# Three constant transfers instead of two, first products two pairs ahead over three PSUM banks, and unread products around the encoder

## The chip, the cores and the metric

The kernel runs on one core of a Trainium2 chip. Its time is the device time of one execution in microseconds. Three executions of the kernel before took 1256.59, 1257.31 and 1257.52 us, so the median is 1257.31 us. The engines are named as the profile names them: PE is TensorE, PEld its loading of weights, DVE VectorE, ACT ScalarE, POOL GpSimd, SP SyncE. SPq and ACTq rows are the issues of DMAs by SP and ACT.

## The reference, cut to what matters

`x` is [32 batch rows, 32 channels, 512]. Four blocks follow one another. The change is in the first of them and where it meets the second.

```python
# 1. encoder: per batch row b, with the weights of its session
xm  = x * (arange(32) < channel_counts[b])[:, None]
h   = gelu(einsum('bct,bch->bht', xm, W_sess[session_ids]) + b_sess[session_ids])   # 64 hidden
out = (einsum('bht,hs->bst', h, W2) + b2) * (arange(512) < seq_lens[b])             # 32 channels
# 2. attention slot: down to 128, gelu, two passes of a bidirectional state-space layer, up to 512
xmid = gelu(out @ w_down.T + b_down)
h = hydra(hydra(xmid))        # projections, causal convolution, decays, products, norm
x = x + (out + (mix of xmid and h) @ w_up.T + b_up)
# 3. attention with a paged cache: q, k, v projections, RMS norm, rotary angles, softmax over 544 keys
# 4. a memory block: top 8 of 128 slots, softmax, gate; added to x
```

The output is [32, 32, 512] in float32.

## The kernel before, in words

Every engine runs a program written out by hand, and semaphores order them. There is no planner; the order of the instructions in the file is the order on the engine.

**The encoder.** The 32 batch rows are 16 pairs. One pair fills 64 partitions (two times 32 channels) of `xc[:, p, :]`, and its weights stand in `wgat[:, p, :]`, a 64x128 block-diagonal tile with one 32x64 session matrix per batch row. `first_layer(p)` (L1628) is one float32 product of 512 columns; it appears in the profile as two MATMUL records. It writes PSUM bank `p % 2`, ACT applies Gelu with a bias into `hbuf[:, p % 4, :]` (L772), and `second_layer(p)` (L1635) multiplies that by `w2` into half of bank 2 or 3. Two pairs are a group, so there are 8 groups `g` of 128 rows. DVE adds the bias and applies the length mask (`masked_output`, L1178, with `maskg` from POOL, L613), PE turns the result in four 128x128 transposes into bank `4 + g % 2` (`turn_output`, L1643), ACT copies it to `condT` (`channel_major`, L761), and PE multiplies it by `w_down` in four accumulating products (`down`, L1651). POOL adds `condT` to `x2T` (L619). After four groups ACT applies Gelu to half of the down projection (`middle`, L756) and then takes two sines for the rotary angles, with a table load before and after (L783, L784).

**The order on PE.** One loop over `g` issues first_layer(2g+1), second_layer(2g), turn_output(g-1), first_layer(2g+2), second_layer(2g+1), down(g-1). first_layer(0) stands ahead of the loop. In group 0 three products that turn columns of constants stand where `down` would (L1676, L1678). first_layer(p) waits for the Gelu of p-2, as the two banks ask.

**The order on SP.** SP issues the DMAs of the encoder: `ints`, the head of the packed constants `pka` (115 KB), the first quarter of `x`, and four of the eight gathers of session matrices of that quarter (ACT issues the other four; `gather`, L412). It then waits until all of that quarter has landed (L440), issues `pkb` (identity and a counting row, 320 KB) and the rest of `pka` (1381 KB), and then for each of the quarters 1 to 3 two transfers of `x` and eight gathers. After that come `x2T`, a table of page numbers, two weight tiles, and a loop that reads and bounds-checks 32 times 16 page numbers (L463); two further weight tiles are issued behind that loop.

**The order on DVE.** It masks the first quarter of the session weights (`mask_weights`, L1156), waits for the rest of `pka` (L1163), builds three column tiles (L1165) and small constants, and then works through mask_weights(1), masked_output(0), the angles, masked_output(1), mask_weights(2) and so on.

**The hydra block** is a loop of two passes. It starts when DVE has copied `xmid` to `u` (L1247). PE's first products in it are L1689 (B and C columns), L1693 (step widths), L1698 and L1704 (a convolution); the product L1720 waits for decays that DVE makes at L1309.

Of the kernel before, what the change touches and what calls it, by code (L numbers as in the profile page):

```python
# [14 lines left out]
F16 = mybir.dt.float16  # L15
# [7 lines left out]
P = 128  # L23
# [81 lines left out]
VLOADS = 16 * (NPP + 4)  # L105
GROUPS, QUARTER = 8, 4
LANDED = 16 * (2 * QUARTER + 2)


def encoder_attention_memory(nc, t):  # L110
    with ExitStack() as ctx:
# [313 lines left out]
        def _(sp):  # L425
# [13 lines left out]
            gather(sp, SP, QUARTER, QUARTER)  # L439
            sp.wait_ge(s_gather[0], LANDED)  # L440
            sp.dma_start(pkb[:, :], t["packb"]).then_inc(s_pkb, 16)
            sp.dma_start(pka[:, head:], t["packa"][:, head:]).then_inc(s_pkr, 16)
            sp.wait_ge(s_wz, 2)
            for q in range(1, 4):
                load_x(q)
                gather(sp, SP, 2 * QUARTER * q, 2 * QUARTER)
            at = COL_A["dskip"][0]
            for q in range(2):
# [146 lines left out]
        def _(pool):  # L595
# [14 lines left out]
            pool.wait_ge(s_masks, 5)  # L610
            pool.wait_ge(s_pkb, 16)
            for g in range(GROUPS):
# [135 lines left out]
        def _(act):  # L748
# [12 lines left out]
            def channel_major(g):  # L761
                act.wait_ge(s_ct, g + 1)
                act.activation(condT[:, :, P * g:P * g + P], bank(4 + g % 2).rearrange("p (k n) -> p k n", k=KC),
                               ACT.Copy).then_inc(s_cT, 1)

            act.wait_ge(s_masks, 7)
            for g in range(GROUPS):
                for p in range(2 * g, 2 * g + 2):
                    act.wait_ge(s_h1, p + 1)
                    if p >= 4:  # L770
                        act.wait_ge(s_co, p - 3)
                    act.activation(hbuf[:, p % 4, :], bank(p % 2), ACT.Gelu, bias=bias1[:, p:p + 1]).then_inc(s_g1, 1)  # L772
                if g >= 1:
                    channel_major(g - 1)
                    if g == 1:
                        act.wait_ge(s_pkb, 16)
                        act.wait_ge(s_pkr, 16)
                    act.activation(tapw[:, g - 1, :], G("ident"), ACT.Copy, scale=A("convx")[:, DCONV + g - 1:DCONV + g]).then_inc(s_al, 1)
                if g == 5:
                    middle(0)  # L780
                    act.wait_ge(s_ang, 2)
                    for n in range(2):
                        act.activation(trig[:, n], trig[:, n], ACT.Sin).then_inc(s_al, 1)  # L783
                    act.activation(idle[:, 1:2], A("chan"), ACT.Gelu)  # L784
# [307 lines left out]

            act.wait_ge(s_pkb, 32)
            for row in (0, VB):
# [36 lines left out]
        def _(dve):  # L1131
# [30 lines left out]
            mask_weights(0)  # L1162
            dve.wait_ge(s_pkr, 16)  # L1163
            for n, name in enumerate(("invf", "qnw", "knw")):
# [61 lines left out]
            reduced_angle(1)  # L1226
            masked_output(5)
            for c in range(2):
                prep(dve.tensor_scalar(outw[:, c, :], A("outw")[:, DM * c:DM * c + DM], A("normw")[:, c:c + 1],
                                       None, ALU.mult))  # L1230
# [273 lines left out]

            dve.wait_ge(s_pkb, 16)
            dve.wait_ge(s_po, KTILES + QTURNS * QTILES)
# [116 lines left out]
        def _(pe):  # L1623

            pe.wait_ge(s_masks, 1)
            pe.matmul(bank(7)[:, 0:B], lhsT=A("bsess", SESS), rhs=onehot[:, :], start=True, stop=True).then_inc(s_bias, 1)

            def first_layer(p):  # L1628

                pe.wait_ge(s_wst, p + 1)  # L1630
                if p >= 2:
                    pe.wait_ge(s_g1, p - 1)
                pe.matmul(bank(p % 2), lhsT=wgat[:, p, :], rhs=xc[:, p, :], start=True, stop=True).then_inc(s_h1, 1)  # L1633

# [8 lines left out]
            def turn_output(g):  # L1643

                pe.wait_ge(s_masks, 11 + g)
                after(pe, s_cT, g - 1)
                for k in range(KC):
                    mm = pe.transpose(bank(4 + g % 2)[:, P * k:P * k + P], cm[:, g % 2, P * k:P * k + P], G("ident"))
                mm.then_inc(s_ct, 1)
# [10 lines left out]

            first_layer(0)
            for g in range(GROUPS):
                first_layer(2 * g + 1)
                second_layer(2 * g)
                if g == 1:
                    pe.wait_ge(s_pkb, 16)
                    pe.wait_ge(s_pkr, 16)
                if g >= 1:
                    turn_output(g - 1)
                if g < GROUPS - 1:  # L1670
                    first_layer(2 * g + 2)
                second_layer(2 * g + 1)
                if g == 0:
                    pe.wait_ge(s_masks, 10)
                    pe.wait_ge(s_pkb, 16)
                    pe.transpose(bank(7)[:, B:B + 64], cols[0:64, 0, :], G("ident", 64)[:, 0:64])  # L1676
# [3 lines left out]
                else:  # L1680
                    down(g - 1)
            turn_output(GROUPS - 1)
            down(GROUPS - 1)

            pe.wait_ge(s_pkb, 16)
            with pe.Fori(0, 2) as i:
# [285 lines left out]

            pe.wait_ge(s_pkb, 32)
            pe.wait_ge(s_hT, TILES)
# [152 lines left out]
```

## Time and profile before

| | before |
|---|---|
| median of three executions | 1257.31 us |
| the profiled execution's own time | 1257.83 us |
| its span, first to last instruction | 1256.0 us |
| mean granted TensorE clock | 0.969 |
| PE busy | 1186.7 us, 94% of the span |
| DVE busy | 853.2 us, 68% |
| ACT busy | 743.9 us, 59% |
| POOL busy | 658.6 us, 52% |

Between the span and the profiled execution's time lie 1.83 us in which no instruction runs. A busy share says how long an engine had an instruction, not that it worked at its peak rate; PE at the low clock counts as busy for twice as long. In the chain of waits and in the timeline, start and duration are in microseconds from the start of the span; a group written x2 is two records.

### The profile page before, as it was taken

To read this page: it belongs to the slowest core of one execution; us is meant where nothing else is said; L and a number is where in the kernel's file an instruction comes from. 1 tells how busy PE (TensorE), PEld (TensorE's weight loads), DVE (VectorE), ACT (ScalarE), POOL (GpSimd) and SP (SyncE) were. 2 spreads that over 40 slices of the span, in tenths; PEclk is the share of its full clock that TensorE was granted. 3 is DMA by queue.
4 is the path that set the end of the run, shared out by engine and by line. 5 is a ranking of instruction groups with operands and counts; after the bars stand their busy time and mean duration, and the time that the engine had idled before them with its cause. 6 is when DMAs were issued, how large, how long until landed. Compare 5 with 4: busy or idle time off the path is not lost.

```text
span 1256.0 us, 32465 instructions
## 1 busy us (share of the span) xinstructions
PE 1186.7 (94%) x9481; PEld 763.9 (61%) x9481; DVE 853.2 (68%) x1880; ACT 743.9 (59%) x1701; POOL 658.6 (52%) x1097
## 2 busy tenths in 40 slices
PE   6989988998999998899999999999999989999995
PEld 2346554444545554688888888888888864444442
DVE  3385855646878888788888888888888865242345
ACT  2454554545567654677777787777778764232124
POOL 4220008665578856677777777777778720000020
PEclk9989989999999999899999999999999999999996
DMA  6200005579677734877777877777777779743001
GB/s 166 106 1 1 0 0 193 188 231 293 190 213 208 229 101 122 203 207 218 213 206 208 216 210 209 209 208 209 208 208 209 215 205 312 191 121 116 1 1 67
DMA packets 153164, 207.53 MB, mean 165 GB/s; under 512 B 16657, under 2 KB 107153, under 8 KB 152850
## 3 DMA queue, kind: packets, MB, share of 16 engines
q1 hardware_dynamic: 134562, 180.96, 51.9%
q10 hardware_dynamic: 18544, 25.86, 6.5%
q8 instruction: 29, 0.48, 0.2%
q14 instruction: 29, 0.24, 0.1%
HBM read 154.33 MB, written 52.43 MB: 165 GB/s over the span
## 4 chain that ended last, share of the span: by engine, by line
PE 80%; POOL 7%; issue 5%; DVE 4%; ACT 2%; DMA 2%; POOLq 1%; SPq 0%; DVEq 0%; ACTq 0%
PE psum L1878 14%; PE psum L1958 13%; PE psum L1907 13%; PE psum L1801 12%; PE psum L1892 9%; PE psum L1910 2%; PE psum L1815 2%; POOL KT L635 2%; PE psum L1890 2%; POOL ab L648 1%; POOL ab L642 1%; PE psum L1641 1%; PE psum L1633 1%; PE psum L1704 1%; PE psum L1880 1%
## 5 line engine op out<-in xcount | busy, mean ns | idle before, releaser
L1801 PE MATMUL psum<-w,x 128*128 128x512 f16 x1152 | 264.8, 382 | 1.9 <-DVE KT L1407 1.3
L1490 DVE CUSTOM_DVE_ANT_0 prob<-psum,mask,nrow 128x544 f32<-128x544 f32 x256 | 199.4, 779 | 89.7 <-PE psum L1880 87.0
L699 POOL TENSOR_SCALAR prob<-prob,ri 128x544 f32<-128x544 f32 x256 | 184.4, 720 | 108.2 <-DVE ri L1497 99.3
L1878 PE MATMUL psum<-kring,q 128*128 128x512 f16 x768 | 224.3, 383 | 5.8 <-DMA q<-q_s 3.5
L1034 ACT ACTIVATE phi<-psum 128x512 f16<-128x512 f32 (+1 forms) x256 | 166.0, 649 | 106.1 <-PE psum L1892 106.0
L1907 PE MATMUL psum<-phi,vring 128*128 128x128 f16 x2048 | 206.7, 219 | 1.7 <-DVE plo L1503 1.7
L1503 DVE TENSOR_TENSOR plo<-psum,phi 128x512 f16<-128x512 f32 (+1 forms) x256 | 193.7, 757 | 13.1 <-ACT phi L1034 4.8
L1026 ACT ACTIVATE prob<-prob,mx 128x544 f32<-128x544 f32 x256 | 191.7, 749 | 12.5 <-DVE mx L1490 5.9
L664 POOL COPY kring<-KT 128x256 f32 x512 | 188.4, 399 | 13.7 <-issue 6.0
L1801 PEld LDWEIGHTS psum<-w,x 128*128 128x128 f16 x1152 | 113.3, 99 | 124.1 <-issue 7.8
L1907 PE MATMUL psum<-plo,vring 128*128 128x128 f16 x1024 | 184.7, 219 | 0.0
L1958 PE MATMUL psum<-wo,o 128*128 128x512 f16 x768 | 168.6, 382 | 2.7 <-DVE o L1546 2.7
L1907 PEld LDWEIGHTS psum<-phi,vring 128*128 128x128 f16 x2048 | 168.1, 98 | 1.9 <-ACT phi L1034 1.9
L1892 PE MATMUL psum<-pkb,prob 128*128 128x128 f32 x1024 | 158.8, 278 | 0.7 <-POOL prob L699 0.7
L1880 PE MATMUL psum<-kring,q 128*128 128x32 f16 x768 | 137.6, 179 | 0.0
L1958 PEld LDWEIGHTS psum<-wo,o 128*128 128x128 f16 x768 | 75.5, 98 | 93.2 <-issue 5.2
L1892 PEld LDWEIGHTS psum<-pkb,prob 128*128 128x128 f32 x1024 | 114.5, 142 | 16.3 <-POOL prob L699 1.5
L1878 PEld LDWEIGHTS psum<-kring,q 128*128 128x128 f16 x768 | 75.4, 98 | 70.0 <-issue 4.3
L669 POOL TENSOR_TENSOR ab<-ab 128x512 f32<-128x512 f32 x64 | 81.1, 1268 | 59.3 <-DVE ab L1389 58.5
L744 POOL TENSOR_TENSOR x2T<-x2T,hT 128x4096 f32<-128x4096 f32 x1 | 9.3, 9319 | 182.9 <-DVE hT L1558 182.9
L1907 PEld LDWEIGHTS psum<-plo,vring 128*128 128x128 f16 x1024 | 100.2, 98 | 1.4
L1386 DVE TENSOR_TENSOR ab<-psum,tabs 128x512 f32<-128x512 f32 x80 | 55.1, 689 | 66.9 <-ACT stage L883 33.6
(284 smaller groups left out, 1899.6 us busy)
## 6 DMA issues: line engine op xcount, KB each, us to landing
vring<-vc_s SPq DMA_DIRECT2D x512, 128.0 KB, 3.1
q_s<-stage SPq DMA_DIRECT2D x16, 1024.0 KB, 5.5
o_s<-oring SPq DMA_DIRECT2D x32, 512.0 KB, 2.6
q<-q_s SPq DMA_DIRECT2D x31, 512.0 KB, 3.3
oland<-o_s SPq DMA_DIRECT2D x8, 1792.0 KB, 12.4
KT<-in_vc ACTq DMA_DIRECT2D x32, 256.0 KB, 3.3
vc_s<-KT ACTq DMA_DIRECT2D x32, 256.0 KB, 4.2
wland<-in_wqT SPq DMA_DIRECT2D x8, 1024.0 KB, 8.4
```

Of the source, the lines that this page charges most:

```text
L664: pool.tensor_copy(kring[:, par, n, :], KT[:, ds(page * (HK * S), HK * S)]).then_inc(s_kc, 1)
L699: pool.tensor_scalar(prob[:, slot, :], prob[:, slot, :], ri[:, slot:slot + 1], PSCALE, ALU.mult, ALU.mult).then_inc(s_pn, 1)
L1026: act.activation(prob[:, slot, :], prob[:, slot, :], ACT.Exp, bias=mx[:, slot:slot + 1], scale=-1.0, accum_out=rs[:, slot:slot + 1]).then_ ...
L1034: act.activation(phi[:, half, LC * u:LC * u + LC + P * u], turned(u), ACT.Copy).then_inc(s_ph, 1)
L1490: dve.tensor_tensor_reduce(out=prob[:, slot, :], in0=score(k), in1=mask[:, k // 8 % 2, :], scale=nrow[:, k // 8 % 2, group(k):group(k) + 1 ...
L1503: dve.tensor_tensor(plo[:, half, at], turned(u), phi[:, half, at], ALU.subtract).then_inc(s_pl, 1)
L1801: mm = pe.matmul(out, lhsT=lhsT, rhs=rhs, start=(k == 0 and a + b == 0), stop=(k == KC - 1 and a == 1))
L1878: pe.matmul(s[:, 0:LC].rearrange("p (a c) -> p a c", c=S), lhsT=q, rhs=kring16[:, par, 0:NPP, l, S * g:S * g + S], start=m == 0, stop=m == 2)
L1880: mm = pe.matmul(s[:, LC:LK], lhsT=q, rhs=kring16[:, par, NPP, l, S * g:S * g + S], start=m == 0, stop=m == 2)
L1892: mm = pe.transpose(bank(4 + u)[:, P * c:P * c + P], prob[:, slot, P * c:P * c + P], G("ident"))
L1907: pe.matmul(o, lhsT=vring[:, par, c, l, D * g:D * g + D], rhs=part[:, half, at], start=(c == 0 and l == 0 and part is phi), stop=False)
L1958: mm = pe.matmul(bank(m), lhsT=o16[:, par, a, r, P * m:P * m + P], rhs=wo16[:, par, b, r, :], start=first and par + r + n == 0, stop=last ...
```

## The change

The middle of `pka` (549 columns with `w_down`, its bias and the column constants) becomes a transfer of its own. It and `pkb` are issued without the wait for the first quarter. The last 2213 columns (`tail`) are issued behind the gathers of quarter 1. The engines that need only the middle or `pkb` wait for both on `s_pkb`; users of the tail wait on `s_pkr`. The first layer runs over banks 0, 1 and 5, two pairs ahead of the second layer. `turn_output` keeps to bank 4 and so waits for ACT's copy of the group before. PE gets products whose result nobody reads (`keep_busy`): 10 before and 16 after its very first product, 8 ahead of the last `down` and 24 behind it. Each is one float16 product of 128x128 by 256 columns of ones.

```diff
+HBANK = (0, 1, 5)
@@ SP
-            sp.wait_ge(s_gather[0], LANDED)
+            tail = COL_A["dtw"][0]
+            sp.dma_start(pka[:, head:tail], t["packa"][:, head:tail]).then_inc(s_pkb, 16)
             sp.dma_start(pkb[:, :], t["packb"]).then_inc(s_pkb, 16)
-            sp.dma_start(pka[:, head:], t["packa"][:, head:]).then_inc(s_pkr, 16)
             for q in range(1, 4):
                 load_x(q)
                 gather(sp, SP, 2 * QUARTER * q, 2 * QUARTER)
+                if q == 1:
+                    sp.dma_start(pka[:, tail:], t["packa"][:, tail:]).then_inc(s_pkr, 16)
@@ POOL, before maskg
-            pool.wait_ge(s_pkb, 16)
+            pool.wait_ge(s_pkb, 32)
@@ ACT
-  act.activation(condT[...], bank(4 + g % 2)..., ACT.Copy)
+  act.activation(condT[...], bank(4)..., ACT.Copy)
-  act.activation(hbuf[:, p % 4, :], bank(p % 2), ACT.Gelu, ...)
+  act.activation(hbuf[:, p % 4, :], bank(HBANK[p % 3]), ACT.Gelu, ...)
   if g == 1:
-                        act.wait_ge(s_pkb, 16)
+                        act.wait_ge(s_pkb, 32)
                         act.wait_ge(s_pkr, 16)
@@ DVE
             mask_weights(0)
-            dve.wait_ge(s_pkr, 16)
+            dve.wait_ge(s_pkb, 32)
...
             masked_output(5)
+            dve.wait_ge(s_pkr, 16)
@@ PE
+            ones16 = ones[:, :].bitcast(F16)
+            def keep_busy(n, count):
+                for _ in range(count):
+                    pe.matmul(bank(n)[:, 0:2 * P], lhsT=ones16[:, 0:P], rhs=ones16, start=True, stop=True)
+            pe.wait_ge(s_wz, 3)
+            keep_busy(6, 10)
             pe.wait_ge(s_masks, 1)
             pe.matmul(bank(7)[:, 0:B], lhsT=A("bsess", SESS), rhs=onehot[:, :], ...).then_inc(s_bias, 1)
+            keep_busy(6, 16)
             def first_layer(p):
                 pe.wait_ge(s_wst, p + 1)
-                if p >= 2:
-                    pe.wait_ge(s_g1, p - 1)
-                pe.matmul(bank(p % 2), ...)
+                if p >= 3:
+                    pe.wait_ge(s_g1, p - 2)
+                pe.matmul(bank(HBANK[p % 3]), ...)
             def turn_output(g):
-                after(pe, s_cT, g - 1)
+                after(pe, s_cT, g)
             first_layer(0)
+            first_layer(1)
             for g in range(GROUPS):
-                first_layer(2 * g + 1)
+                if g < GROUPS - 1:
+                    first_layer(2 * g + 2)
                 second_layer(2 * g)
-                if g == 1:
-                    pe.wait_ge(s_pkb, 16)
-                    pe.wait_ge(s_pkr, 16)
                 if g >= 1:
                     turn_output(g - 1)
                 if g < GROUPS - 1:
-                    first_layer(2 * g + 2)
+                    first_layer(2 * g + 3)
                 second_layer(2 * g + 1)
...
             turn_output(GROUPS - 1)
+            keep_busy(3, 8)
             down(GROUPS - 1)
-
-            pe.wait_ge(s_pkb, 16)
+            keep_busy(3, 24)
+            pe.wait_ge(s_pkr, 16)
```

The later waits on `s_pkb` count one transfer more (48 instead of 32 for the constants of block 4, 32 instead of 16 elsewhere).

## Rows read from the trace of the kernel before

**Rows 1.** Who waited for whom on PE, 0 to 76 us: total, times, longest.
```profile
PE psum L1676 <- DVE cols L1165: 2.6, 1, 2.6
PE psum L1689 <- DVE u L1247: 2.3, 1, 2.3
PE psum L1641 <- ACT hbuf L772: 2.3, 1, 2.3
```
**Rows 2.** Chain that ended last, 0 to 130 us: start, duration, what.
```profile
8.21 11.24 DMA pka<-in_packa
...
26.36 1.25 PE psum L1633 x2
...
40.18 1.09 PE psum L1657 x8
41.27 1.05 PE psum L1633 x2
42.32 1.00 PE psum L1641 x2
43.33 0.59 PE psum L1648 x4
```
**Rows 3.** Timeline of PE, encoder: start, duration, line, operands, idle before.
```profile
8.23 3.78 PE L1633 MATMUL psum<-xc,wgat 64*128 64x512 f32 x4 [3.75 <-DVE wgat L1160]
...
25.27 1.10 PE L1648 MATMUL psum<-pkb,cm 128*128 128x128 f32 x4
...
70.15 1.16 PE L1657 MATMUL psum<-condT,pka 128*128 128x128 f32 x8 [0.75 <-ACT condT L763]
```
**Rows 4.** Timeline of SP's DMA issues: start, duration of issuing, line.
```profile
3.40 1.86 SPq L420 DMA_DIRECT2D wgat<-in_wsess  x4
7.81 0.36 SPq L441 DMA_DIRECT2D pkb<-in_packb  x1
...
10.34 4.39 SPq L420 DMA_DIRECT2D wgat<-in_wsess  x8
```
**Rows 5.** Timeline of DVE, 0 to 75 us.
```profile
7.89 0.87 DVE L1160 TENSOR_SCALAR wgat<-wgat,cmask 64x128 f32<-64x128 f32 x4 [2.53 <-DMA wgat<-in_wsess]
19.48 0.90 DVE L1165 COPY cols<-pka 128x128 f32<-128x128 f32 x3 [10.72 <-DMA pka<-in_packa]
...
23.02 1.32 DVE L1160 TENSOR_SCALAR wgat<-wgat,cmask 64x128 f32<-64x128 f32 x4
```
**Rows 6.** Timeline of POOL, 0 to 75 us.
```profile
14.10 12.38 POOL L613 TENSOR_SCALAR maskg<-pkb,seqcol 128x512 f32<-128x512 f32 x8 [11.22 <-issue]
```
**Rows 7.** Timeline of PE where block 3 begins: float16 products of 512 columns.
```profile
191.28 4.91 PE L1801 MATMUL psum<-w,x 128*128 128x512 f16 x22
```
**Rows 8.** Timeline of ACT around the sines.
```profile
50.52 1.14 ACT L758 ACTIVATE xmid<-psum,pka 128x512 f32<-128x512 f32 x1
...
55.54 1.25 ACT L772 ACTIVATE hbuf<-psum,bias 128x512 f32<-128x512 f32 x2
```
**Rows 9.** Stretches: length, busy us per engine, granted clock (PEclk), DMA share, GB/s.
```profile
56.00:58.00 2.00, 1.74 (x6) 0.78 (x6) 0.00 (x0) 0.78 (x2) 0.00 (x0) 0.86 0.00 0
64.00:66.00 2.00, 2.00 (x5) 0.56 (x4) 1.39 (x3) 0.68 (x1) 0.00 (x0) 0.93 0.00 0
1218.00:1220.00 2.00, 2.00 (x16) 1.56 (x15) 0.37 (x2) 1.71 (x3) 0.00 (x0) 1.00 0.00 0
```
**Rows 10.** Timeline of PE in the first hydra pass.
```profile
89.41 0.76 PE L1714 MATMUL psum<-Ct,Bt 16*32 16x34 f32 x64
91.53 5.40 PE L1720 MATMUL psum<-Rm,pka 128*128 128x512 f32 x8 [1.36 <-DVE Rm L1309]
```
**Rows 11.** Timeline where block 3 begins: SP's issues, then ACT.
```profile
207.82 0.38 SPq L458 DMA_DIRECT2D wland<-in_wkT  x1
...
228.51 0.60 ACT L923 ACTIVATE KT<-psum 128x512 f16<-128x512 f32 x1 [1.44 <-PE psum L1801]
```

More of the change, by code:

```diff
@@ L762, in channel_major @@
                 act.wait_ge(s_ct, g + 1)
-                act.activation(condT[:, :, P * g:P * g + P], bank(4 + g % 2).rearrange("p (k n) -> p k n", k=KC),
+                act.activation(condT[:, :, P * g:P * g + P], bank(4).rearrange("p (k n) -> p k n", k=KC),
                                ACT.Copy).then_inc(s_cT, 1)
@@ L771, in _ @@
                         act.wait_ge(s_co, p - 3)
-                    act.activation(hbuf[:, p % 4, :], bank(p % 2), ACT.Gelu, bias=bias1[:, p:p + 1]).then_inc(s_g1, 1)
+                    act.activation(hbuf[:, p % 4, :], bank(HBANK[p % 3]), ACT.Gelu, bias=bias1[:, p:p + 1]).then_inc(s_g1, 1)
                 if g >= 1:
@@ L1091, in _ @@
                 act.activation(htok[:, n, :], bank(n), ACT.Copy, scale=1 / WSCALE).then_inc(s_ht, 1)
-            act.wait_ge(s_pkb, 32)
+            act.wait_ge(s_pkb, 48)
             for row in (0, VB):
@@ L1503, in probs_low @@
                 dve.tensor_tensor(plo[:, half, at], turned(u), phi[:, half, at], ALU.subtract).then_inc(s_pl, 1)
-            dve.wait_ge(s_pkb, 16)
+            dve.wait_ge(s_pkb, 32)
             dve.wait_ge(s_po, KTILES + QTURNS * QTILES)
@@ L1623, in _ @@
         def _(pe):
+            ones16 = ones[:, :].bitcast(F16)
[4 more added lines that the diff above has]
+            keep_busy(6, 10)
             pe.wait_ge(s_masks, 1)
             pe.matmul(bank(7)[:, 0:B], lhsT=A("bsess", SESS), rhs=onehot[:, :], start=True, stop=True).then_inc(s_bias, 1)
+            keep_busy(6, 16)
             def first_layer(p):
                 pe.wait_ge(s_wst, p + 1)
-                if p >= 2:
-                    pe.wait_ge(s_g1, p - 1)
-                pe.matmul(bank(p % 2), lhsT=wgat[:, p, :], rhs=xc[:, p, :], start=True, stop=True).then_inc(s_h1, 1)
+                if p >= 3:
+                    pe.wait_ge(s_g1, p - 2)
+                pe.matmul(bank(HBANK[p % 3]), lhsT=wgat[:, p, :], rhs=xc[:, p, :], start=True, stop=True).then_inc(s_h1, 1)
             def second_layer(p):
@@ L1645, in turn_output @@
                 pe.wait_ge(s_masks, 11 + g)
-                after(pe, s_cT, g - 1)
+                after(pe, s_cT, g)
                 for k in range(KC):
-                    mm = pe.transpose(bank(4 + g % 2)[:, P * k:P * k + P], cm[:, g % 2, P * k:P * k + P], G("ident"))
+                    mm = pe.transpose(bank(4)[:, P * k:P * k + P], cm[:, g % 2, P * k:P * k + P], G("ident"))
                 mm.then_inc(s_ct, 1)
@@ L1674, in _ @@
                     pe.wait_ge(s_masks, 10)
-                    pe.wait_ge(s_pkb, 16)
+                    pe.wait_ge(s_pkb, 32)
                     pe.transpose(bank(7)[:, B:B + 64], cols[0:64, 0, :], G("ident", 64)[:, 0:64])
@@ L1682, in _ @@
             turn_output(GROUPS - 1)
+            keep_busy(3, 8)
             down(GROUPS - 1)
-            pe.wait_ge(s_pkb, 16)
+            keep_busy(3, 24)
+            pe.wait_ge(s_pkr, 16)
             with pe.Fori(0, 2) as i:
@@ L1971, in _ @@
             turn_tokens(TILES - 1)
-            pe.wait_ge(s_pkb, 32)
+            pe.wait_ge(s_pkb, 48)
             pe.wait_ge(s_hT, TILES)
```

## The prediction

> **What bounds the kernel now.** I read the page first: PE is busy 94% of the span, so a gain must come from where PE waits or runs at its low rate. Then the waits of PE over the first 76 us [rows 1], the chain of waits over the same stretch [rows 2], the timelines of each engine, and the granted clock in stretches. They show three things.
>
> First, the encoder starts slowly. PE starts its first pairs at 8.23 us [rows 3], stands for 2.6 us before the column products [rows 1], and reaches its first turn_output only at 25.27 us [rows 3]. The stop is DVE's: it waits from 8.8 to 19.48 us for the rest of `pka` [rows 5], which the chain shows as 11.24 us of one transfer [rows 2]. Second, this early part runs at the low one of TensorE's two rates: four records of a first layer take 3.78 us [rows 3], two take 1.05 us later [rows 2]. The column of the granted clock reads 1.00 here, but the durations say 1.2 GHz; the records of the clock begin later. Third, once warm the encoder is bound by PE alone: down 1.09, first 1.05, second 1.00, turn 0.59, first 1.05, second 1.00, in sum 5.78 us for a group, without a gap [rows 2].
>
> **The change part by part.** I time the first turn_output, since everything behind it is nearly the same program. The chain has it end at 26.36 us [rows 2].
>
> *Start of the first layer.* A float16 product of 512 columns costs 4.91 / 22 = 0.22 us start to start [rows 7], so 256 columns cost 0.11 us at the full rate and, doubled as the float32 pairs are, 0.21 us at the low one. The first 10 can start when `ones` is set, at about 2.8 us, and end by 4.9 us; `bsess` follows, 1.1 us later than before. Bias and masks still come before 7.89 us, when the session weights land [rows 5], so this delay is hidden. The 16 others take between 16 x 0.11 = 1.8 us and 16 x 0.21 = 3.4 us from 5.3 us, and end between 7.1 and 8.7 us. The first layer could start at 8.23 us [rows 3]. I take 8.5 us. Bound from above: no overlap between products, 382 ns each as the page has the mean of that line, 26 x 0.38 = 9.9 us, a start near 13 us; the start-to-start row is nearer, as the products have no dependence. The unread ones use all 128 rows and columns, back to back, so I take it that the clock is up by then.
>
> *The gathers of quarter 0 in company.* `pka`'s middle is issued when the gathers are, at 3.40 + 1.86 = 5.26 us [rows 4], behind them on the same queue. The old pair was issued at 7.81 us [rows 4]. Gathers of ACT may share the DMA engines with it for a moment: 0 to 0.5 us, I take 0.
>
> *Constants.* Middle and `pkb` are 0.6 MB issued by 6.1 us. `pkb` alone took 2.9 us in section 6 of the page; I take 9.5 us for both. DVE's columns are then ready by 10.5 us (0.90 us, [rows 5]) instead of 20.4, ahead of PE. The masks of POOL do not move: POOL starts them at 14.10 us, held by nothing but its own loop of session checks ("issue", [rows 6]), the first ready at 15.7 us.
>
> *Quarter 1.* Its eight gathers take 4.39 us to issue [rows 4]. With SP free at 5.26 us, two constants (0.8 us), two transfers of x (0.95) and the reading of session numbers (0.75) ahead, they end at 12.2 us. Quarter 0 landed 7.81 - 5.26 = 2.55 us after its last issue [rows 4], so quarter 1 lands at 14.8 and the first masked pair is there at 15.1 us. (The masking of four took 0.87 alone, 1.32 beside POOL [rows 5].)
>
> *PE's path to the first turn.* 8.5 + four first layers (4.2) + two second layers (2.0) + the column products (0.5) = 15.2 us: PE arrives as quarter 1 does. Then first 1.05, second 1.0, turn 0.59: 17.85 us. masked_output(0) is ready by 17.0 us. So this point comes 26.36 - 17.85 = 8.5 us earlier, and by then one more first layer is done, which before cost 1.25 us right behind the turn [rows 2]. **Sum so far: 9.8 us.**
>
> *The tail of `pka`.* It is issued at 12.2 us. ACT needs it before its first `tapw`, and behind that stands the Gelu of pair 4, which PE wants at 22.0 us; so it must land by 20.9 us. By the row, 11.24 us for 1381 KB [rows 2] scaled to 1106 KB gives 9.0 us, landing at 21.2 us, 0.3 us late. Unscaled it is 23.4, 2.5 us late; below, nothing. I take 0.3 us. The Trainium skill ("DMA: Bandwidth & Descriptors", the anatomy of one DMA) fits one transfer as 2.0 us plus its bytes over 436 GB/s, measured for transfers that GpSimd issues: an estimate of 4.6 us and no wait here at all. The row of this kernel, with gathers and x in the same engines, is over twice the page's figure for its size, so the sum goes by the row.
>
> *Three banks and two pairs ahead.* In the steady state PE never waits [rows 2], so the lead gains nothing there. The single bank 4 for the turn costs nothing: ACT's copy is done some 3 us before the next turn.
>
> *The stop at the sines.* ACT is away from 50.52 to 55.54 us [rows 8] and PE waits 2.3 us [rows 1]. Between turn_output(4) and the product that waits stand two first layers, one second layer and one down in both orders, so the stop stays. Behind it the clock fell (0.86 of 56 to 58 us) and rose again (0.93 of 64 to 66) [rows 9]: 6.8 us at the low rate, 3.4 us lost. I keep that as it is; its absence is a rival below.
>
> *End of the encoder.* The last down waits 0.75 us for ACT [rows 3]. Eight unread products take 0.9 us with 0.6 us of that gap usable: 0.3 us lost. The 24 behind take 2.6 us where PE idles 2.3 [rows 1]; the 0.3 us are covered, since DVE is next on the path (negA, released at 74.1, done only at 77.6 us), and the copy of PE's result was done 1.8 us before it was used. If the clock were low there they would take 5.1 us and cost up to 1.1 us.
>
> *The first hydra pass.* With the clock kept up PE finishes its early products sooner, waits for ACT's copies of C, and idles longer than the 1.36 us before L1720 [rows 10]. L1720 took 5.40 us [rows 10], against 4 x 1.05 = 4.2 at the full rate, as it ran in part at the low one. Its low spell may grow: between 1.7 us gained and 1.7 lost, I take 0.4 lost. Nothing in front gains, for DVE's chain sets it.
>
> *Absorption.* SP issues the next weights at 207.82 us [rows 11] because its page checks run 173 us by themselves from the landing of the table. That end moves only about 2 us. It would bind where the value tile of 228.51 us [rows 11] needs the store issued behind it, about 212 us with its landing: 16 us of slack before, 9 after. It does not bind.
>
> **Total:** 9.8 - 0.3 - 0.3 - 0.4 = 8.8 us. From the profiled execution's 1257.83 us (span 1256.0 and 1.83 around it) that is 1249.0; from the median, which lies 0.5 lower, 1248.5. I say 1248.6 us, own range 1246.5 to 1250.5, chance 0.54.
>
> **Rivals.**
>
> *The low spell behind the sines vanishes.* Its 3.4 us come on top: 1245.2 us. For: the fall depends on how 2.3 us of idling meets the work around it, which moves by 9 us. Against: the work on both sides is alike. 0.15.
>
> *The clock falls again in the start.* Right after the unread products come first layers with 64 rows and second layers with 64 columns, then transposes and perhaps a wait for quarter 1. A spell like the one in [rows 9] costs 3.4 us: 1252.0 us. Against: at 1218 us products of at most 64 rows ran on with the clock at 1.00 [rows 9]. The Trainium skill ("TensorE: Matmul & The Clock Gate", Part 4) says that a transpose does not count as work for the clock; with the 0.5 and 0.6 us of transposes as idling the fall would be likelier, yet each steady group holds 0.59 us of them [rows 2] and the clock stayed up, so the chance stays small. 0.12.
>
> *The tail lands late*, at 23.4 us: 2.2 us more, 1250.8 us. 0.08.
>
> *The change does not do what it says*: the unread products do not lift the clock, and PE runs at the low rate to the first turn. 8.7 + 8.0 + 4.0 + 1.0 + 2.0 + 2.0 + 1.0 = 26.7 us, no earlier than before; with one first layer more done the gain is 0.9 us: 1256.9 us. For: before, 9.6 us of unbroken first and second layers from 8.23 us did not lift it. 0.06.
>
> *Slower.* The same place, and the clock rises later than at that turn. Each group at the low rate costs 5.8 us more, so it decides from a sixth of a group on; one group more gives 1257.8 - 0.9 + 5.8 = 1262.7 us. Against: before, the clock was up one product behind its first turn (1.25 us, [rows 2]). 0.05.
>
> **How the numbers follow.** A difference under 0.2% (2.5 us) can't be told from none here. Faster: 0.54 + 0.15 + 0.12 + 0.08 = 0.89, and 0.01 of the case at 1256.9 for its lower edge: 0.90. Same: the other 0.05 of that case. Slower: 0.05. The range 1244.5 to 1252.5 takes in the first four cases and leaves out 0.11 and their edges.
>
> **What would show it.** In the profile after: PE's first layer near 8.5 us at 1.05 us per pair; DVE's columns near 10 us; no wait of PE over 0.5 us before 50 us; the first turn_output ending near 18 us; `u` copied at 63 to 64 us instead of 72.6; the wait for the Gelu behind the sines again near 2.3 us. I am wrong if pairs take 2.0 us from 8.5 us on, if PE waits for session weights or the tail, if the hydra passes are longer by more than 2 us together, or if `u` comes 9 us earlier and the end does not.

## The result and the profile after

The changed kernel takes 1242.53 us (four executions, 1240.49 to 1243.63), the kernel before 1256.95 us beside it (four, 1255.36 to 1257.52). The ratio is 0.9885 with a 95% interval of 0.9868 to 0.9903: 14.4 us faster. I had said 1248.6 us with a range down to 1244.5, so the time lies 2 us under the range. Measured twice more, beside the later runs, the changed kernel took 1244.9 us both times, against 1255.5 and 1256.1 us for the kernel before there (ratios 0.9899, 0.9858 to 0.9941, and 0.9920, 0.9888 to 0.9952).

| profiled execution | before | after |
|---|---|---|
| own time | 1257.83 us | 1242.43 us |
| span | 1256.0 us | 1240.6 us |
| end of the first turn_output (start of what follows it) | 26.36 us | 17.73 us |
| copy of `u` starts | 72.59 us | 59.67 us |
| first product of the up projection | 182.3 us | 169.8 us |
| first scores of the paged attention | 495.6 us | 483.1 us |
| first product of the output projection | 1033.5 us | 1019.9 us |
| last record of that projection's line | 1203.3 us | 1188.0 us |

PE's timeline of the kernel after, columns as in [rows 3]:

```profile
2.81 2.32 PE L1634 MATMUL psum<-ones 128*128 128x256 f16 x10 [2.81 <-POOL wbc L603]
5.05 0.63 PE L1639 MATMUL psum<-onehot,pka 8*128 8x32 f32 x2
5.62 3.14 PE L1634 MATMUL psum<-ones 128*128 128x256 f16 x16
8.69 2.84 PE L1647 MATMUL psum<-xc,wgat 64*128 64x512 f32 x6
11.46 1.07 PE L1655 MATMUL psum<-hbuf,pka 128*64 128x512 f32 x2
...
17.14 0.66 PE L1662 MATMUL psum<-pkb,cm 128*128 128x128 f32 x4
...
47.53 1.07 PE L1655 MATMUL psum<-hbuf,pka 128*64 128x512 f32 x2 [2.28 <-ACT hbuf L775]
...
56.29 1.04 PE L1634 MATMUL psum<-ones 128*128 128x256 f16 x8
57.20 1.16 PE L1671 MATMUL psum<-condT,pka 128*128 128x128 f32 x8
58.20 2.78 PE L1634 MATMUL psum<-ones 128*128 128x256 f16 x24
```

The unread products fill 2.8 to 8.7 us. Three first layers (six records) then take 2.84 us together, so the clock is at its high level (2.4 GHz) when they start, where before two (four records) took 3.78 us [rows 3]. The first turn_output starts at 17.14 us instead of 25.27 [rows 3]. Between 8.7 us and `u` the only stop of PE that the waits show is the one for the Gelu behind the sines, 2.28 us as before [rows 1]:

```profile
PE psum L1634 <- POOL wbc L603: 2.8, 1, 2.8
PE psum L1655 <- ACT hbuf L775: 2.3, 1, 2.3
```

SP's issues in the kernel after show the middle of `pka` and `pkb` behind the first gathers, and the tail at 11.80 us:

```profile
5.30 0.42 SPq L442 DMA_DIRECT2D pka<-in_packa  x1
5.77 0.43 SPq L443 DMA_DIRECT2D pkb<-in_packb  x1
...
11.80 0.42 SPq L449 DMA_DIRECT2D pka<-in_packa  x1
```

DVE of the kernel after. The column tiles follow the first masks at once, where DVE stood 10.72 us before [rows 5], and `u` comes at 59.67 us:

```profile
8.24 0.86 DVE L1163 TENSOR_SCALAR wgat<-wgat,cmask 64x128 f32<-64x128 f32 x4 [1.74 <-DMA wgat<-in_wsess]
9.16 0.50 DVE L1168 COPY cols<-pka 128x128 f32<-128x128 f32 x3
...
13.33 0.87 DVE L1163 TENSOR_SCALAR wgat<-wgat,cmask 64x128 f32<-64x128 f32 x4 [2.06 <-DMA wgat<-in_wsess]
...
59.67 0.96 DVE L1251 COPY u<-xmid 128x1024 f32<-128x1024 f32 x1 [1.56 <-ACT xmid L761]
```

Behind the stop at the sines the granted clock stays at 1.00, where it had fallen before [rows 9]. The stretches of the kernel after (length, busy us of PE, PEld, DVE, ACT and POOL, granted clock, DMA share, GB/s):

```profile
46.00:48.00 2.00, 0.47 (x1) 0.19 (x2) 0.00 (x0) 1.99 (x4) 0.00 (x0) 1.00 0.00 0
48.00:50.00 2.00, 2.00 (x8) 0.71 (x6) 0.00 (x0) 0.83 (x3) 0.10 (x1) 1.00 0.00 0
```

So the 15.4 us between the two spans are 12.9 us until `u`, less 0.4 in the two hydra passes (109.7 before and 110.1 us after, from `u` to the up projection), and 2.9 us that came later, where the order of the work is the same in both kernels.

### The profile page after: what moved, and what is told of

The parts are those of the page before. It is cut to its first block, busy times and chain, and to the rows that moved or that the text cites. A ratio compares the mean times of both kernels' runs of the same rounds, so it can differ in the third digit from the quotient of the medians.

```text
span 1240.6 us, 32581 instructions
## 1 busy us (share of the span) xinstructions
PE 1175.4 (95%) x9539; PEld 762.8 (61%) x9539; DVE 851.3 (69%) x1880; ACT 743.4 (60%) x1701; POOL 661.0 (53%) x1097
## 4 chain that ended last, share of the span: by engine, by line
PE 79%; POOL 6%; DVE 4%; issue 4%; ACT 3%; DMA 2%; POOLq 1%; ACTq 0%; DVEq 0%; SPq 0%
PE psum L1893 14%; PE psum L1922 13%; PE psum L1973 13%; PE psum L1816 11%; PE psum L1907 9%; PE psum L1925 2%; PE psum L1830 2%; PE psum L1905 2%; POOL KT L638 1%; PE psum L1655 1%; PE psum L1647 1%; POOL ab L651 1%; PE psum L1719 1%; PE psum L1895 1%; PE psum L1735 1%
```

## The experiments

Each kernel was timed beside the kernel before on the same chip. A median is given with the ratio to the kernel before and its 95% interval. "`u` at" is the start of the copy of `u` in the kernel's profile.

### Which part carries the gain

**The constants alone.** The kernel before with SP's transfers and all waits of the change; order, banks and PE's products as before.

```diff
-            sp.wait_ge(s_gather[0], LANDED)
+            sp.dma_start(pka[:, head:tail], ...).then_inc(s_pkb, 16)
             sp.dma_start(pkb[:, :], t["packb"]).then_inc(s_pkb, 16)
-            sp.dma_start(pka[:, head:], ...).then_inc(s_pkr, 16)
+                if q == 1: sp.dma_start(pka[:, tail:], ...).then_inc(s_pkr, 16)
```

> Only the constants in three transfers and the waits that go with them; old order, two banks, no unread products. Theory (the gain is the sum of a stop of 2.6 us and of work at the low rate of TensorE until the first turn_output): the stop of 2.6 us goes, the low rate stays from 8.2 us to about the first turn_output, which ends near 23.5 us; gain 2.6 to 4 us, about 1253.5 us. Rival (the transfers are most of the change, since PE then never idles and so warms up by itself): the clock is up within the first two pairs, and the gain is 8 us or more, 1249 us or less. In either case the low spell behind the sines may or may not come, 3.4 us.

1253.59 us against 1257.94, ratio 0.9979 (0.9955 to 1.0003). The time is as the theory had it (the median is 4.4 us under its neighbour's, with an interval that reaches 1), but the profile is not: `u` is at 72.97 us, no earlier than before. PE's timeline in this kernel:

```profile
8.73 3.78 PE L1636 MATMUL psum<-xc,wgat 64*128 64x512 f32 x4 [3.18 <-DVE wgat L1162]
...
18.24 0.37 PE L1676 MATMUL psum<-pkb,cols 64*128 64x64 f32 x1
...
24.10 2.07 PE L1636 MATMUL psum<-xc,wgat 64*128 64x512 f32 x2
...
28.00 2.05 PE L1660 MATMUL psum<-condT,pka 128*128 128x128 f32 x8
```

PE runs from 8.73 us on without a stop, and still at the low rate until 30 us. Removing the stop let PE work sooner, and it stayed slow longer: in the first profile of the kernel before the clock rose at 26.7 us. (These moments are read from the durations of PE's records, since the granted clock is recorded only from the first fall on.)

**The kernel before once more.**

> The kernel before once more, for a second profile. Theory (chance): the clock may stay up behind the sines, with u copied near 69.2 us instead of 72.6. Rival (property): the fall at 57.4 us is there again, and the same 3.4 us are lost.

1254.39 us, ratio 0.9994 (0.9978 to 1.0010) to its own neighbours. The fall behind the sines is there again and `u` is at 72.86 us. Something else is new. In this execution the rest of `pka` landed 7.2 us after its issue instead of 11.2, and the column products follow without a stop:

```profile
16.05 1.97 PE L1641 MATMUL psum<-hbuf,pka 128*64 128x512 f32 x2
17.95 0.37 PE L1676 MATMUL psum<-pkb,cols 64*128 64x64 f32 x1
```

The transfer in the first profile of the kernel before, and then in this one (size, us from issue to landing):

```profile
pka<-in_packa SPq DMA_DIRECT2D x1, 1381.0 KB, 11.2
```

```profile
pka<-in_packa SPq DMA_DIRECT2D x1, 1381.0 KB, 7.2
```

The two other runs that issue it in the same way (the unread products alone, and the stop filled as well) have 6.4 and 6.7 us. So the 2.6 us stop of [rows 1] is not in every execution, and where it is missing nothing is gained at `u`: the clock came up at 30.0 us instead of 26.7.

**The changed kernel without unread products.**

```diff
-            keep_busy(6, 10)
-            keep_busy(6, 16)
-            keep_busy(3, 8)
-            keep_busy(3, 24)
```

> The changed kernel with all four groups of unread products left out. Theory: as with the constants alone, since three banks and the lead of two pairs gain nothing where PE has no gap: within 1 us of that run, about 1253.5 us. Rival (the lead is worth something of its own): 2 us or more faster than the constants alone. The first layers take 2.0 us per pair up to the first turn_output in both theories.

1257.31 us, ratio 1.0004 (0.9980 to 1.0028); `u` at 70.58 us. Transfers, banks and order together gain nothing that can be told. In the median it was 3.7 us slower than the constants alone, measured on the same chip, against my "within 1 us", though its `u` is 2.4 us earlier. The two profiles place the difference behind the encoder, 3.5 us in the hydra passes and 1.2 from there to the first scores; why it is there stays open.

**The unread products alone**, in the kernel before.

```diff
+            keep_busy(6, 10)
             pe.matmul(bank(7)[:, 0:B], lhsT=A("bsess", SESS), ...)
+            keep_busy(6, 16)
...
+            keep_busy(3, 8)
             down(GROUPS - 1)
+            keep_busy(3, 24)
```

> The kernel before with the four groups of unread products alone; constants, banks and order as before. Theory (PE at the full rate early only reaches the stop for the constants sooner): pairs take 1.05 us from about 8.7 us on, PE then stands until 20.4 us for the column products, 7 us or more, the clock falls in that stop, and the gain is 0 to 3 us, about 1256 us. Rival (the clock alone is worth most of it): 1252 us or less.

1254.24 us, ratio 0.9994 (0.9978 to 1.0011); `u` at 70.10 us. PE now stands for DVE twice. First DVE waits 5.92 us for `pka`, until 14.84 us; then it still has its small constants and the masks of quarter 1 to do, which start at 19.65 us, before the tile that PE wants:

```profile
PE psum L1658 <- DVE cm L1183: 4.0, 1, 4.0
...
PE psum L1686 <- DVE cols L1165: 1.8, 1, 1.8
```

The clock falls in the longer stop and stays low to 28 us (stretches of the same kernel, with the granted clock):

```profile
20.00:22.00 2.00, 0.00 (x0) 0.00 (x0) 1.97 (x5) 0.00 (x0) 2.00 (x3) 0.85 0.30 63
22.00:24.00 2.00, 1.89 (x5) 1.21 (x6) 0.56 (x1) 0.76 (x2) 2.00 (x2) 0.50 0.89 220
```

**The stop filled as well**: the kernel before with the unread products, and 14 and 34 more in the two stops.

```diff
                 if g == 0:
+                    keep_busy(6, 14)
                     pe.wait_ge(s_masks, 10)
...
                 if g == 1:
+                    keep_busy(6, 34)
                     pe.wait_ge(s_pkb, 16)
```

> The kernel before with the unread products, and 14 and 34 more of them where PE stood 1.8 and 4.0 us for DVE in the run of the unread products alone. Theory (there the clock fell in the stop at 21.4 us for 6.8 us, which gave back what the early full rate had gained): no fall before 50 us, first turn_output still at about 22 us, since DVE and the gathers set it, u copied at 66.5 to 67.5 us instead of 70.1, time 1250 to 1252 us. Rival: u at 69 us or later.

1252.62 us, ratio 0.9987 (0.9964 to 1.0011), with a wide spread (1249.24 to 1261.72; the profiled execution, at 1249.58, is one of the fastest three of ten); `u` at 67.47 us. The clock did not fall before 52.7 us, the first turn_output is at 22.43 us (22.11 with the unread products alone), and `u` is 2.6 us earlier than there, as the theory has it; the median is half a microsecond over what I had said. It still lacks what the earlier constants and gathers give: the changed kernel has its first turn_output at 17.14 us. The timeline of PE:

```profile
18.71 3.88 PE L1630 MATMUL psum<-ones 128*128 128x256 f16 x34
22.43 0.60 PE L1658 MATMUL psum<-pkb,cm 128*128 128x128 f32 x4
```

**Too few unread products**: the changed kernel with 2 and 4 at the start and none around the last down.

```diff
-            keep_busy(6, 10)
+            keep_busy(6, 2)
-            keep_busy(6, 16)
+            keep_busy(6, 4)
-            keep_busy(3, 8)
-            keep_busy(3, 24)
```

> The changed kernel with 2 and 4 unread products at the start instead of 10 and 16, and none around the last down. Theory (what counts is whether the clock is up before the first layers start): 6 products do not lift it, pairs take 2.0 us until 25 to 30 us, u is copied at 70 to 71 us as without any, and the time is about 1256 us, all of the gain lost. Rival (early constants and the lead carry the gain, the products only a part): 1250 us or less.

1255.87 us, ratio 0.9997 (0.9978 to 1.0016); `u` at 74.36 us. The time is as the theory had it, `u` comes 3.4 us later than the 71 us that I had named. All of the gain is lost with the constants early and the lead in place. PE's timeline has no stop behind 8.42 us and the low rate; the clock rose at 37 us, the latest of all:

```profile
8.42 5.49 PE L1647 MATMUL psum<-xc,wgat 64*128 64x512 f32 x6 [3.04 <-DVE wgat L1163]
...
25.50 2.07 PE L1647 MATMUL psum<-xc,wgat 64*128 64x512 f32 x2
```

So the gain takes two parts together. The clock has to be up before the first layers start, and nothing may stop PE behind that. Each part alone has an interval that reaches 1 (constants 0.9979, products 0.9994, everything but the products 1.0004), which leaves room for a few microseconds but not for the whole, and together they are worth 11 to 14 us. Early constants and unread products without the third bank, the next run, have nearly all of it.

**Two banks.** The changed kernel with the first layer over banks 0 and 1, one pair ahead.

```diff
-HBANK = (0, 1, 5)
+HBANK = (0, 1)
-                if p >= 3:
-                    pe.wait_ge(s_g1, p - 2)
+                if p >= 2:
+                    pe.wait_ge(s_g1, p - 1)
```

> The changed kernel with the first layer over banks 0 and 1 alone and one pair ahead, as before; constants and unread products as changed. Theory (the lead gains nothing): 1242.5 us plus or minus 1, and no wait of PE for a Gelu ahead of the sines. Rival (at the full rate the lead hides ACT's Gelu): PE waits for hbuf once per group, 0.3 us or more each, 1245 us or more.

1244.41 us, ratio 0.9909 (0.9873 to 0.9944); `u` at 60.22 us, with one wait of 0.35 us more than the changed kernel, for the masked output and not for a Gelu. In this pair of profiles the lead of two pairs is worth half a microsecond in the encoder. The median lies above the 1242.5 plus or minus 1 that I had said, but seven executions from 1242.58 to 1250.45 us don't decide between the two theories.

**Without the unread products around the last down.**

```diff
-            keep_busy(3, 8)
-            keep_busy(3, 24)
```

> The changed kernel without the 8 and the 24 unread products around the last down; the 10 and 16 at the start stay. Theory (the end of the encoder is set by ACT and DVE, and the 8 and 24 only fill gaps of PE): 1242.5 us plus or minus 1. Rival (they keep the clock up where it counts): the first hydra pass is longer, 1244.5 to 1246 us.

1241.89 us, ratio 0.9881 (0.9838 to 0.9924), as the theory had it. The 8 and 24 gain nothing that shows. In this profile the clock fell behind the sines and `u` is at 62.55 us.

### The clock behind the sines

**The changed kernel twice more.**

> The changed kernel once more, for a second profile. Question: is the missing low spell behind the sines a property of the new kernel or chance? Theory (chance: the 2.3 us stop of PE is there in every kernel, and the clock falls behind it in some executions): the spell of 3 to 7 us may appear here, and the times of single executions spread by 2 to 3 us. Rival (a property of the change): the clock stays at 1.00 from 30 to 60 us here too, and comes back as a fall only in kernels without the change.

1244.87 us, ratio 0.9899 (0.9858 to 0.9941). The same program, and here the clock falls behind the same stop:

```profile
46.00:48.00 2.00, 0.59 (x2) 0.19 (x2) 0.00 (x0) 1.93 (x4) 0.00 (x0) 1.00 0.00 0
48.00:50.00 2.00, 2.00 (x7) 0.96 (x6) 0.00 (x0) 0.14 (x1) 0.00 (x0) 0.52 0.00 0
50.00:52.00 2.00, 2.00 (x3) 0.50 (x4) 0.00 (x0) 1.46 (x4) 1.26 (x1) 0.50 0.00 0
```

and `u` comes at 62.72 us, 3.05 us later than in the first profile.

> The changed kernel a third time, in five rounds, as the measure for the run beside it. 1242 to 1244 us; the fall behind the sines may be there or not.

1244.93 us, ratio 0.9920 (0.9888 to 0.9952), single executions from 1241.59 to 1252.70. It fell once more, at 48.3 us, within the stop, and stayed low for 10.2 us; `u` is at 65.60 us. The start was late too: PE waited 0.48 us for `onehot`, the 16 products ran at the low rate, and the clock rose only within the first layers, which ended 1.52 us later than in the first profile. Its timeline of PE:

```profile
6.16 3.59 PE L1634 MATMUL psum<-ones 128*128 128x256 f16 x16
9.68 3.37 PE L1647 MATMUL psum<-xc,wgat 64*128 64x512 f32 x6
```

**Without the sines.** ACT's two sines and their table loads are left out, so the rotary tables are wrong in this kernel and its time counts only as the price of the stop.

```diff
-                    for n in range(2):
-                        act.activation(trig[:, n], trig[:, n], ACT.Sin).then_inc(s_al, 1)
-                    act.activation(idle[:, 1:2], A("chan"), ACT.Gelu)
+                    for n in range(2):
+                        act.activation(trig[:, n, 0, 0:1], trig[:, n, 0, 0:1], ACT.Copy).then_inc(s_al, 1)
```

> The changed kernel without the two sines and their two table loads (the rotary angles stay angles, so this part of the computation is left out). Theory: PE's stop of 2.3 us for the Gelu behind them goes, and no clock can fall there: 2.3 us less than the changed kernel, about 1240.2 us, and with the low spell gone from every execution the spread is smaller. Rival (ACT's 5 us come back elsewhere): less than 1 us.

1242.05 us beside 1244.87 for the changed kernel, ratio to before 0.9884 (0.9851 to 0.9917); `u` at 57.13 us. Against the profile of the changed kernel without a fall that is 2.5 us, the stop itself, and there is no fall in 40 to 58 us. The profiled execution took all of it back further on: behind `u` it is 3.6 us longer than the first profile of the changed kernel.

**The stop filled** with 36 unread products of 128 columns ahead of second_layer(12). This kernel computes everything.

```diff
             def second_layer(p):
+                if p == 12:
+                    for _ in range(36):
+                        pe.matmul(bank(7)[:, 384:512], lhsT=ones16[:, 0:P], rhs=ones16[:, 0:P], start=True, stop=True)
                 pe.wait_ge(s_g1, p + 1)
```

> The changed kernel with 36 more unread products of 128 columns ahead of second_layer(12), that is inside PE's 2.3 us stop behind the sines (36 x 0.057 = 2.05 us at the full rate, so the stop is filled and not made longer). Theory (the spell of 6.8 us behind the stop comes from PE's idling and in some executions only): no fall of the clock between 40 and 58 us, u copied at 59.5 to 60.0 us as in the first profile of the changed kernel and not at 62.7 as in the second; mean gain 1 to 2 us. Rival (the fall has nothing to do with the idling): a fall between 45 and 50 us is seen all the same, or u comes later than 60.5 us.

1242.11 us, ratio 0.9900 (0.9876 to 0.9924); `u` at 59.7 us.

> The changed kernel with 36 more unread products in the stop behind the sines, again, in five rounds beside the changed kernel. Theory (a fall there in about half of the executions, 3 us each): 1 to 2 us faster than the changed kernel in the median. Rival (the clock makes up for it later, as the passes of hydra and the projections have their own falls): no difference that can be told.

1241.67 us (1240.38 to 1243.07), ratio 0.9891 (0.9865 to 0.9917), beside 1244.93 (1241.59 to 1252.70) for the changed kernel. In both profiles the clock stays up and `u` is at 59.7 and 59.4 us. PE's timeline and the stretch behind it, second profile:

```profile
44.93 2.18 PE L1654 MATMUL psum<-ones 128*128 128x128 f16 x36
47.27 1.07 PE L1658 MATMUL psum<-hbuf,pka 128*64 128x512 f32 x2 [0.16 <-ACT hbuf L775]
```

```profile
48.00:50.00 2.00, 2.00 (x8) 0.80 (x8) 0.00 (x0) 1.03 (x3) 0.36 (x1) 1.00 0.00 0
```

The stop ends when it did. What it no longer does is to pull the clock down. The intervals against the kernel before overlap those of the changed kernel, so the 3.3 us between the medians are likely, not certain. It has the lowest median of all versions, though the one without the products around the last down (1241.89) is as low within the noise.

Over all profiles with the stop unfilled, the clock fell there in 10 of 13: in all seven that lack the early constants or enough unread products, and in three of six whose encoder is as changed (again, again2 and the one without the end products; not in the first profile, two banks and the hydra filling below). Each of the ten falls lies within 0.8 us before and 1.4 us behind the end of the stop, and they last 3.4 us (three of them), 6.8 (six) or 10.2. Without the stop, or with it filled, the clock fell in none of four (without the sines, the two fillings of the sines, and both fillings). That speaks for the stop as the cause, together with where the falls lie, but it is not proof: if half of the executions of the changed encoder fall, four of four without a fall come about by luck once in 16. That the fall is chance within one program is shown, by the three profiles of the same kernel. Whether the change makes it rarer stays open; seven of seven against three of six can't settle it.

### The hydra passes

```diff
                 convolve(0)
+                keep_busy(1, 24)
                 pe.wait_ge(s_xs, 7 * i + 4)
...
                 mm.then_inc(s_GG, 1)
+                keep_busy(1, 12)
                 pe.wait_ge(s_R, 2 * i + 2)
```

> The changed kernel with 24 unread products ahead of the wait for ACT's copies of C and 12 behind the products of B and C, in both hydra passes, where PE idled 2.75 and 1.32 us in the first pass of the changed kernel. Theory (the low spells of the passes, 6.8 us at 76.4 us and 3.4 us at 131 us, come from this idling and lie on the path, as the products of the decays and the second convolution are the chain there): the time from the copy of u to the up projection falls from 110 to 105 to 107 us, and the kernel by 3 to 5 us. Rival (DVE's chain covers it): less than 1 us, 109 us or more.

1246.40 us, ratio 0.9924 (0.9900 to 0.9947), against both theories. The interval overlaps those of the changed kernel, which was not measured beside it. With the filling of the sines too:

> Both fillings together. Theory: their gains add, 4 to 6 us under the changed kernel, about 1238 us, and the times of single executions spread less, since two places where the clock fell by chance are gone. Rival (the clock falls elsewhere instead, or PE is not the bound there): within 1.5 us of the changed kernel, about 1242.5 us.

1246.87 us, ratio 0.9926 (0.9905 to 0.9946), and again outside both theories. Beside it on the same chip the filling of the sines alone took 1242.11 us, and no execution with both was as fast as the slowest with that one (1245.73 to 1247.54 against 1241.21 to 1245.55), so the hydra filling costs time. The first pass did shorten, from 54.6 us (60.9 to 115.5 us in the first profile of the changed kernel) to 54.1. In the second pass PE has far less idle time at this place, and the products are on its path. First the changed kernel, then the filled one:

```profile
128.37 0.75 PE L1729 MATMUL psum<-Ct,Bt 16*32 16x34 f32 x64 [0.31 <-ACT Ct L831]
130.73 5.40 PE L1735 MATMUL psum<-Rm,pka 128*128 128x512 f32 x8 [1.61 <-DVE Rm L1313]
```

```profile
129.61 2.78 PE L1634 MATMUL psum<-ones 128*128 128x256 f16 x24
132.32 0.76 PE L1730 MATMUL psum<-Ct,Bt 16*32 16x34 f32 x64
133.01 1.48 PE L1634 MATMUL psum<-ones 128*128 128x256 f16 x12
134.33 1.88 PE L1737 MATMUL psum<-Rm,pka 128*128 128x512 f32 x4
```

Both second passes begin at 115.5 us; the product of the decays starts 3.6 us later with the filling. In the filled kernel the clock had also fallen from 118.3 to 121.8 us, ahead of this place, and in the changed kernel's first profile not, so PE had no idle time left there to fill. By the up projection 1.4 us of the 3.6 are left: `u` to there takes 111.5 us in both filled kernels, 110.1 in the first profile of the changed kernel, and 106.1 to 110.1 in all 15 profiles without this filling. The two falls that the filling aimed at (76.4 and 131 us) are gone, and others are there (94.5 and 118.3 us), so the falls moved and nothing was bought back. The rest of the 4.3 us between the medians of the two single fillings can't be put down to it: in their profiles 3.7 us lie between the first product of keys and values and the first scores, which the filling does not touch. I had read the idle time of the first pass and put it into a loop of two.

## Why the prediction missed

The step that failed is the term for the low spell behind the sines: 3.4 us of loss, read from one execution and carried over as fixed. In the profiled execution after the change the clock did not fall there, and `u` came at 59.67 us instead of the 63 to 64 that I had named. Another 2.9 us, which the prediction had at nothing, lie behind the encoder, within what the same stretch varies by between executions. The terms one by one:

- **Start of the first layer**: said 8.5 us, measured 8.69. The 16 products started at 5.62 us instead of 5.3 and cost 0.19 us each on average, between the two rates, as the clock rose among them. I took it that the clock would be up by their end; in again2 and in both hydra fillings all 16 ran at the low rate, and the first layer started at 9.68, 9.14 and 9.14 us, later than the 8.7 us of my own slow case.
- **The gathers of quarter 0 in company**: said no cost. DVE masks at 8.24 instead of 7.89 us, hidden by the unread products.
- **Constants**: the column tiles said ready by 10.5 us, done at 9.66.
- **Quarter 1**: said first masked pair at 15.1 us, measured at 13.6. That left PE no wait.
- **The first turn_output**: said to end at 17.85 us, next work begins at 17.73. The sum of 9.8 us is right as a total: the first down starts at 19.79 instead of 28.55 us, 8.8 us earlier, with one first layer more done. The stop of 2.6 us, which this takes in, is not a saving by itself: where it is missing without unread products, the clock came up 3.3 us later and `u` no earlier (constants, before_again).
- **The tail of `pka`**: said 0.3 us lost, measured none. ACT's `tapw` of the kernel after follows its copy at once, so the tail, issued at 11.80 us, had landed by then:

```profile
17.84 0.60 ACT L766 ACTIVATE condT<-psum 128x512 f32<-128x512 f32 x1 [3.53 <-PE psum L1662]
18.33 0.39 ACT L781 ACTIVATE tapw<-pkb,pka 128x128 f32<-128x128 f32 x1
```

  Its landing took 6.1 us:

```profile
pka<-in_packa SPq DMA_DIRECT2D x1, 1106.5 KB, 6.1
```

  and 5.4 to 6.7 us over the 13 profiles with three transfers. My row, scaled to 9.0 us, was one execution again: the same 1381 KB took 11.2, 7.2, 6.4 and 6.7 us in the four profiles that have them. Scaled from the three others it would have been 5.1 to 5.8 us. What made the first one slow stays open. The figure of the Trainium skill ("DMA: Bandwidth & Descriptors", the anatomy of one DMA), 4.6 us as an estimate, lies under all 13, and nearer to them than 9.0 does.
- **The end of the encoder**: said 0.3 us lost to the 8 products. The last down starts 1.35 us behind the start of the last turn in both kernels (57.20 - 55.85 and 70.15 - 68.80), so nothing was lost, and without them nothing is gained.
- **The sines**: the step that failed. The stop was predicted right, 2.3 us. The low spell behind it was taken from one execution as a fixed 3.4 us ("I keep that as it is"), and its absence got a chance of 0.15. Three profiles of the same kernel show it absent (`u` at 59.67), 3.0 us (62.72), and an estimated 4.4 us (65.60, less 59.67 and the 1.52 us of the late start). Over the six profiles with the changed encoder and the stop it was absent in three.
- **The hydra passes**: 0.4 us lost as said, 109.7 to 110.1 us, and this is luck. Another execution of the kernel before took 108.6 us there, and again and again2 took 110.0 and 108.5.
- **Behind the encoder**: said nothing. The profiled pair differs by 2.9 us there, 1.2 in the attention (523.7 against 522.5 us from its first to its last scores) and 1.7 in the output projection (169.8 against 168.1). In the latter the clock fell once in the kernel before, for 3.4 us, which is the 1.7. The stretches of that projection, before and then after:

```profile
1033.00:1204.00 171.00, 170.50 (x796) 78.81 (x796) 59.19 (x43) 45.01 (x30) 0.00 (x0) 0.99 0.50 138
```

```profile
1019.50:1190.50 171.00, 169.64 (x800) 78.80 (x800) 60.53 (x47) 46.65 (x32) 0.00 (x0) 1.00 0.50 138
```

  Such falls come and go between executions of one program: the projection took 169.5 us in again and 168.1 in again2, and the stage of the keys, values and queries 299.4, 295.8 and 297.4 us in the three profiles of the changed kernel. From `u` to the end of the span the 15 profiles without the hydra filling took 1177.2 to 1184.5 us; the pair compared here has 1183.4 and 1181.0.

So the size of the main effect was near, 9.2 us said at `u` (9.8 less twice 0.3) and 9.9 measured in again, where the spell is there. Against the profiled execution the miss is the spell's 3 us and the 2.9 us behind the encoder, which went the same way; of the other three executions of that measurement there is no profile. Over the three measurements the gain is 10.6, 11.1 and 14.4 us, all over the 8.8 that I said. How much of the remaining 2 us is a rarer fall behind the sines and how much chance further on stays open. My range also took the spread of three executions (1256.59 to 1257.52) for the spread of the kernel. In the later measurements the kernel before ran from 1248.17 to 1261.46 us.

## What to carry to other kernels

Price an early stop and the clock together: time that PE wins by starting sooner is lost again while its clock is down, and a clock lifted with unread products can be lost again in the next stop. Take a stop and a clock fall as two terms, read the fall from several executions, and give it a chance instead of a duration. The same holds for a transfer that others run beside: one execution had 11.2 us where three had 6.4 to 7.2. Before filling an idle place inside a loop, read it in every pass.

## What the runs showed of the hardware

- Being busy did not lift TensorE's clock soon by itself. With the constants alone PE worked from 8.73 us without a stop and its pairs took 2.0 us until 30 us; without any unread products the rate rose at 25 us after 17 us of such work, and with six of them at the start at 37 us. Behind 26 float16 products of 128 rows and 128 columns, back to back but for one small product, the clock was up at 6.4 to 10.8 us in all twelve profiles that have them. No run here tells the number of these products from their type and size. The Trainium skill ("TensorE: Matmul & The Clock Gate", Part 1) says that activity releases the throttle; the rows agree for the float16 products, and show that 17 to 28 us of float32 layers with 64 rows or 64 columns, with column products and turns among them, went by at the low rate here.
- Once up, the clock held through the same layers: from 8.69 to 47 us in the kernel after, without a fall.
- One stop of 2.28 us ends in a fall in some executions of a program and in none in others. The low level then lasted 3.4, 6.8 or 10.2 us, and a spell of 6.8 us put `u` 3.05 us later.
- The same 1381 KB transfer, issued at the same place, took 6.4 to 11.2 us to land in four profiles.
